# Pairwise field products of a recommender: four passes over the batch, and 448 of 780 pairs with the batch on the partitions

## The edit

The batch is taken in four passes of 1, 1, 2 and 4 tiles. The rows units cover one block of 8 fields from stage 4 and two from stage 8 (before: two from stage 16), so they hold 28 x 16 = 448 pairs instead of 20 x 16 = 320; 176 blocks of two places are left to the fields and own units, instead of 240. Transposes and most tasks of the dense layers get a bank of their own (`side`), and the folds have one bank instead of two. The product slots go from 10 to 15. The weights lie in two half rings of 2,560 columns instead of three slots of 2,560, with eight semaphores. `xt` is a ring of 16 stacks, staged gathers a ring of 24 tiles. In the two-tile pass two stages are transposed and copied together. The shares by which the sums are dealt out and the constants of the rehearsal are new.

```diff
-PASSES = ((0, 2), (2, 4), (4, 8))
+PASSES = ((0, 1), (1, 2), (2, 4), (4, 8))
+PAIRED = 2
 TURN_BANKS = 2
 TURN_SLOTS = 3
-PRODUCT_SLOTS = 10
+SUM_BANKS = 1
+PRODUCT_SLOTS = 15
 SCALAR_PAIRS = 4
-W_SLOTS = 3
-STAGED_SLOTS = 6
+W_COLUMNS = 5120
+W_LOADS = 8
+STAGED_TILES = 24
+X_STACKS = 16
 FIELD_TILES = 6
 GROUP = 32
-LATER_BLOCK = 16
-RUN = 7
+FIRST_BLOCK = 4
+LATER_BLOCK = 8
+FEW = 2
+RUN = 10
...
-MLP_PACE = 1.0
+MLP_PACE = 0.6
 GATHER_SLACK = 6000
-PACE = 1.2
-
-QUOTA = ({"scalar": 0.88, "gpsimd": 0.10, "vector": 0.02},
-         {"scalar": 0.60, "gpsimd": 0.40, "vector": 0.00},
-         {"scalar": 0.69, "gpsimd": 0.31, "vector": 0.00})
-BACKLOG = {"scalar": 17920, "gpsimd": 4500, "vector": 8000}
+PACE = 1.0
+
+QUOTA = ({"scalar": 0.78, "gpsimd": 0.00, "vector": 0.22},
+         {"scalar": 0.94, "gpsimd": 0.00, "vector": 0.06},
+         {"scalar": 0.56, "gpsimd": 0.44, "vector": 0.00},
+         {"scalar": 0.55, "gpsimd": 0.45, "vector": 0.00})
+BACKLOG = {"scalar": 8601, "gpsimd": 4218, "vector": 7680}
...
     def row_blocks(self, k):
-        return 0 if k < 4 else 1 if k < LATER_BLOCK else 2
+        return 0 if k < FIRST_BLOCK else 1 if k < LATER_BLOCK else 2
...
+        self.load_at, self.load_after = self.rings([layout.width_of(self.stages[s][1]) for s in self.loaded],
+                                                        W_COLUMNS, 2)
...
+    def rings(self, sizes, room, count):
+
+
+        at, after, ends = [], [], [0] * count
+        for n, size in enumerate(sizes):
+            pos = ends[n % count] if ends[n % count] + size <= room // count else 0
+            ends[n % count] = pos + size
+            at.append(n % count * (room // count) + pos)
+            after.append(max((j for j in range(n) if at[j] < at[n] + size and at[n] < at[j] + sizes[j]), default=None))
+        return at, after
...
             free = sum(map(slot_free, range(PRODUCT_SLOTS)))
             if sums_ready and (mode[0] == "cols" or len(sums_ready) >= RUN or free <= 1
-                               or (not unit_ok and len(sums_ready) > 1) or u == len(units)):
+                               or (not unit_ok and len(sums_ready) >= FEW) or u == len(units)):
                 return fold()
...
         uacc = ps("uacc", [P, TURN_SLOTS, TURN_BANKS, BANK])
-        zacc = ps("zacc", [P, 2, BANK])
+        zacc = ps("zacc", [P, SUM_BANKS, BANK])
+        side = ps("side", [P, 1, BANK])
...
             def take_turn(kind, n):
 
-                t = turn_of[kind, n] - TURN_SLOTS
-                if t >= 0:
-                    kind, n = turns[t]
+                if (kind, n) in side_of:
+                    before = plan.side[:side_of[kind, n]][-1:]
+                else:
+                    before = turns[:turn_of[kind, n] - TURN_SLOTS + 1][-1:] if turn_of[kind, n] >= TURN_SLOTS else []
+                for kind, n in before:
                     if kind == "unit":
                         pe.wait_ge(prod_ready, n + 1)
```

More of the change, by code:

```diff
@@ L62, in __init__ @@
         self.dense = self.rows - (self.row_tiles - 1) * P
+        assert self.dense + 16 <= P and self.tiles == 7
     def row_blocks(self, k):
-        return 0 if k < 4 else 1 if k < LATER_BLOCK else 2
+        return 0 if k < FIRST_BLOCK else 1 if k < LATER_BLOCK else 2
     def first(self, k):
@@ L150, in __init__ @@
         self.loaded = [s for s, (_, k) in enumerate(self.stages) if layout.width_of(k)]
+        self.load_at, self.load_after = self.rings([layout.width_of(self.stages[s][1]) for s in self.loaded],
+                                                        W_COLUMNS, 2)
         self.staged = [s for s, (_, k) in enumerate(self.stages) if 2 * k >= 16]
+        self.staged_at, self.staged_after = self.rings([self.tiles_of(self.stages[s][0]) for s in self.staged],
+                                                       STAGED_TILES, 1)
+        self.groups = []
+        for p in range(len(PASSES)):
+            step = 2 if p >= PAIRED and 2 * self.tiles_of(p) * P <= BANK else 1
+            self.groups += [(p, k, k + step) for k in range(0, F // 2, step)]
+        self.group_of = [g for g, (_, k0, k1) in enumerate(self.groups) for _ in range(k0, k1)]
+        self.half_stages = sum(t1 <= self.NB for _, t1 in PASSES) * (F // 2)
         width = B // HALVES
@@ L179, in __init__ @@
         self.out_by = {}
-        self.turns = []
+        self.turns, self.side = [], []
         self.slot_of, self.slot_before = {}, {}
@@ L183, in __init__, with stack @@
         self.rehearse()
+    def rings(self, sizes, room, count):
[6 more added lines that the diff above has]
+        return at, after
+    def stack(self, p, k):
+        wide = self.tiles_of(p) * P
+        before = 0 if p == len(PASSES) - 1 else PASSES[p][0] * P * X_STACKS
+        return before + k % X_STACKS * wide, wide
     def half_of(self, p):
@@ L231, in freed_by, with field_ends, region_ends @@
         return {"unit": ("product", n), "transpose": ("x_copy", n), "mlp": ("mlp_out", n)}[kind]
[L233 to L239, removed]
+    def field_ends(self, p):
+        ends = [q for q in range(p) if PASSES[q][0] < PASSES[p][1] - FIELD_TILES]
+        return self.of_stage[(max(ends) + 1) * (self.F // 2) - 1][-1] if ends else None
+    def region_ends(self, group):
+        p, k0, k1 = self.groups[group]
+        ends = []
+        if p == len(PASSES) - 1:
+            at, _ = self.stack(p, k0)
+            last, wide = self.stack(p, k1 - 1)
+            for q in range(p):
+                lo = PASSES[q][0] * P * X_STACKS
+                if lo < last + wide and at < lo + self.tiles_of(q) * P * X_STACKS:
+                    ends.append((q + 1) * (self.F // 2) - 1)
+        if k0 >= X_STACKS:
+            ends.append(p * (self.F // 2) + FIRST_BLOCK - 1)
+        return self.of_stage[max(ends)][-1] if ends else None
     def rehearse(self):
@@ L278, in turn_free, with side_free @@
             return len(self.turns) < TURN_SLOTS or have(self.freed_by(self.turns[-TURN_SLOTS]))
+        def side_free():
+            return not self.side or have(self.freed_by(self.side[-1]))
         def lag(u):
@@ L291, in z_free @@
         def z_free(u):
-            return units[u].p < 2 or have(("mlp", self.last_zt))
+            return self.half_of(units[u].p) == 0 or have(("mlp", self.last_zt))
         def sync():
             n = todo["load"]
-            if n < len(self.loaded) and (n < W_SLOTS or units_done(self.loaded[n - W_SLOTS])):
+            if n < len(self.loaded) and (self.load_after[n] is None or units_done(self.loaded[self.load_after[n]])) and (
+                    n < W_LOADS or units_done(self.loaded[n - W_LOADS])):
                 return ("load", n), *dma(475, max(400, 2.2 * layout.width_of(stages[self.loaded[n]][1])))
-            if late_loads and late_loads[0] == "w1" and n > 24:
+            if late_loads and late_loads[0] == "w1" and n > len(self.loaded) // 3:
                 return ("w1", 0), 4000, 8000
@@ L310, in gather_ok @@
             if f < 16:
-                return p < 2 or have(("product", self.of_stage[F // 2 - 1][-1]))
-            j = self.staged.index(s) - STAGED_SLOTS
-            return j < 0 or have(("transpose", self.staged[j]))
+                return self.field_ends(p) is None or have(("product", self.field_ends(p)))
+            j = self.staged_after[self.staged.index(s)]
+            return j is None or have(("transpose", self.group_of[self.staged[j]]))
         def gpsimd():
@@ L332, in scalar @@
             s = todo["x_copy"]
-            if s < len(stages) and have(("transpose", s)):
-                return ("x_copy", s), 0.83 * self.tiles_of(stages[s][0]) * P + 160, None
+            if s < len(self.groups) and have(("transpose", s)):
+                p, k0, k1 = self.groups[s]
+                return ("x_copy", s), 0.83 * (k1 - k0) * self.tiles_of(p) * P + 160, None
             n = todo["evac"]
             if n < len(self.in_bank) and all(have(("sum", u, 0)) for u in self.in_bank[n]) and (
-                    n < 2 * layout.sum_tiles or have(("mlp", self.last_h1))):
+                    self.half_of(n // layout.sum_tiles) == 0 or have(("mlp", self.last_h1))):
                 return ("evac", n), 0.83 * self.tiles_of(n // layout.sum_tiles) * P + 160, None
@@ L369, in run @@
         def run(shape, step, cost, latency):
-            extra = 0 if mode[0] == shape else 200
+            extra = 0 if mode[0] == shape else 120 if shape == "cols" else 200
             return step, cost + extra, cost + extra + latency
@@ L374, in tensor @@
             s = todo["transpose"]
-            can_transpose = s < len(stages) and have(("gather", stages[s][0], 2 * stages[s][1] + 1)) and turn_free() \
-                and s - stage_now() <= X_AHEAD and (self.region_ends(s) is None
-                                                    or have(("product", self.region_ends(s))))
+            can_transpose, early = False, 0
+            if s < len(self.groups):
+                p, k0, k1 = self.groups[s]
```

(79 more changed lines are left out.)

12 lines of the change are left out of this document (7 added, 5 removed).

## The program it belongs to

```python
e = jnp.stack([tbl_f[ids[:, f]] for f in range(40)], axis=1)     # (1024, 40, 64)
viW = jnp.einsum('bpd,pde->bpe', e[:, i_idx], W)                 # W: (780, 64, 64)
z = jnp.einsum('bpe,bpe->bp', viW, e[:, j_idx])                  # (1024, 780)
h = jnp.concatenate([z, dense_ctx], axis=1)                      # dense_ctx: (1024, 16)
h = jnp.maximum(h @ W_top1 + b_top1, 0.0)                        # 796 -> 512
h = jnp.maximum(h @ W_top2 + b_top2, 0.0)                        # 512 -> 256
y = h @ W_top3                                                   # 256 -> 1
```

## The kernel as it stood

| what | before |
| --- | --- |
| time, median of 3 (lowest to highest) | 656.07 us (655.18 to 656.64) |
| the profiled execution: its time, its span | 657.82 us, 655.8 us |
| VectorE busy | 484.1 us (74%) |
| GpSimd busy | 393.2 us (60%) |
| weight loads of TensorE | 298.6 us (46%) |
| moved by DMA | 53.38 MB, mean 81 GB/s |
| chain that ended last: TensorE, GpSimd, issue | 50%, 33%, 11% |

### Profiler output for the unedited kernel

One profiled execution on the slowest core, in us unless ns is written; L12 is line 12 of the kernel. 1 busy time (PEld: TensorE's weight loads), 2 busy tenths in 40 slices (PEclk: granted clock), 3 DMA queues, 4 the chain that ended last, 5 costly groups with the idle time before them and its releaser, 6 DMA issues.

```text
span 655.8 us, 13556 instructions
## 1 busy us (share of the span) xinstructions
PE 619.3 (94%) x3984; PEld 298.6 (46%) x3984; DVE 484.1 (74%) x471; ACT 484.4 (74%) x3755; POOL 393.2 (60%) x414
## 2 busy tenths in 40 slices
PE   0778999999979999999999999999999999999997
PEld 0334555555535555545654344433433333333355
DVE  0358888989769889979347967788889899847910
ACT  1079999899998754777439999676556698966842
POOL 5777777777787687888778877777611122202110
PEclk9789999999999999999999999999999999999999
DMA  2344444431575443511323322222212211000000
GB/s 66 70 127 137 128 148 142 121 112 36 139 237 151 133 149 96 173 29 30 81 52 82 97 76 73 78 81 44 67 65 73 72 29 54 1 1 0 1 0 1
DMA packets 21786, 53.38 MB, mean 81 GB/s; under 512 B 7729, under 2 KB 9137, under 8 KB 19794
## 3 DMA queue, kind: packets, MB, share of 16 engines
q1 hardware_dynamic: 11474, 42.02, 19.7%
q0 software_dynamic: 10240, 10.51, 8.4%
HBM read 52.50 MB, written 0.00 MB: 80 GB/s over the span
## 4 chain that ended last, share of the span: by engine, by line
PE 50%; POOL 33%; issue 11%; DMA 2%; DVE 2%; ACT 2%; DVEq 0%; POOLq 0%; ACTq 0%
POOL emb L713 16%; PE uacc L896 15%; PE uacc L886 13%; POOL staged L713 12%; PE zacc L909 11%; PE uacc L937 5%; POOL prod L724 5%; PE uacc L942 2%; DMA staged<-in_tbl,idx 2%; DVE prod L805 2%; PE uacc L890 1%; ACT prod L743 1%; PE uacc L868 1%; PE uacc L947 1%; PE uacc L929 0%
## 5 line engine op out<-in xcount | busy, mean ns | idle before, releaser
L743 ACT ACTIVATE prod<-prod 128x64 f32<-128x64 f32 x1824 | 436.5, 246 | 87.4 <-DVE prod L805 87.2
L743 ACT ACTIVATION_READ_ACCUMULATOR prod<-prod 128x1 f32 x1824 | 349.9, 192 | 0.0
L805 DVE TENSOR_TENSOR prod<-uacc,xt 128x1024 f32<-128x1024 f32 (+1 forms) x260 | 288.4, 1135 | 67.9 <-PE uacc L896 64.1
L805 DVE TENSOR_TENSOR prod<-uacc,emb 128x1024 f32<-128x1024 f32 x160 | 194.2, 1219 | 57.5 <-PE uacc L886 56.9
L896 PE MATMUL uacc<-xt,w_sb 64*128 64x256 f32 (+1 forms) x1320 | 226.8, 462 | 4.6 <-ACT xt L734 2.6
L713 POOL DMA_INDIRECT staged<-in_tbl,idx x192 | 181.5, 945 | 60.1 <-issue 52.0
L886 PE MATMUL uacc<-w_sb,xt 64*128 64x512 f32 x640 | 170.9, 615 | 5.0 <-ACT xt L734 3.1
L896 PEld LDWEIGHTS uacc<-xt,w_sb 64*128 64x128 f32 x1320 | 122.9, 188 | 108.9 <-issue 67.7
L724 POOL TENSOR_TENSOR prod<-prod 128x512 f32<-128x512 f32 x90 | 90.5, 1005 | 131.9 <-DVE prod L805 127.9
L909 PE MATMUL zacc<-prod,pick 128*32 128x256 f32 (+1 forms) x1440 | 148.8, 461 | 1.8 <-DVE prod L805 1.7
L713 POOL DMA_INDIRECT emb<-in_tbl,idx x128 | 121.1, 946 | 40.4 <-issue 35.5
(11 more groups left out here) (22 smaller groups left out, 87.6 us busy)
## 6 DMA issues: line engine op xcount, KB each, us to landing
w_sb<-in_weights SPq DMA_DIRECT2D x6, 1152.0 KB
w_sb<-in_weights SPq DMA_DIRECT2D x6, 1024.0 KB
w_sb<-in_weights SPq DMA_DIRECT2D x6, 896.0 KB
w_sb<-in_weights SPq DMA_DIRECT2D x6, 768.0 KB
w_sb<-in_weights SPq DMA_DIRECT2D x6, 640.0 KB
w_sb<-in_weights SPq DMA_DIRECT2D x3, 1280.0 KB
w_sb<-in_weights SPq DMA_DIRECT2D x6, 512.0 KB
staged<-in_tbl,idx POOLq DMA_INDIRECT x192, 2.5
```

The costliest lines, as they stand in the source:

```text
L743: last = act.activation(pv[:, j * D:(j + 1) * D], pv[:, j * D:(j + 1) * D], ACT.Copy, accum_out=zv[:, j:j + 1])
L805: dve.tensor_tensor(v, u_in, e, ALU.mult).then_inc(prod_ready, 1)
```

## On the chip

Change in run time: -1.5%.

The changed kernel takes 646.27 us (median of 4, 643.87 to 647.04) against 655.89 us before (median of 4). The ratio is 0.9847, with a 95% interval of 0.9818 to 0.9876: faster by 1.5%, or 9.6 us.

A forecast was written before the change was run, and what follows sets the result against it. The prediction took TensorE to bound the kernel, busy 619.3 of 655.8 us. From 656 us it took 24 for less TensorE work and 8 at the start, and added 8 for new waits: 632 us, range 614 to 650.

The forecast's parts named there:

- the 8 us put down for all new waits together: Whole kernel: fuller ScalarE with late product slots, four weight crossings in half rings, and single side and sum banks add 8 us.
- the cause it led with: Sums on ScalarE: it comes level with TensorE at about 588 us busy, and product slots come free later.
- not 141: Sums on ScalarE: it does 141 row units, not 114, at 16 x 0.239 us, 103 us more.
- Two gathers for a stage in place of four: Kernel start: a one-tile stage needs two gathers, not four, taking 8 us off the 16.1 us of waits.
- 26 us less group time and 24 us less busy time: TensorE: extra rows work against fewer blocks nets about 26 us less group time, some 24 of busy time.
- as forecast (68): TensorE's rows units: 8 more combinations at 8.5 us each add 68 us.
- 54 to 62: TensorE's fields units: 64 fewer blocks at 1.05 us, less 5 to 13 us given back, save 54 to 62 us.
- 32 to 39: TensorE's folds: 64 fewer blocks at 0.62 us, less 1 to 8 us given back, save 32 to 39 us.
- a block taken away from the folds saves 0.62 us: TensorE's folds: each of the 64 blocks removed was priced at the mean, 0.62 us.

## Afterwards

### Why the prediction was wrong in its size

The forecast was 632 us, 24 us less than before; the kernel took 646.3 us, 9.6 us less. The direction was right. In the profiled executions the span fell by 10.6 us. TensorE's busy time fell by 17.3 us (forecast 24), its idle time in the first 60 us by 5.3 us (forecast 8), and its idle time after that rose by 12.0 us (forecast 8). So 6.7 us are missing in the work, 2.7 at the start and 4.0 in the waits.

**The step that failed for the time is the 8 us put down for all new waits together** (the sums on ScalarE and the slots of products, the weights, the single banks), and the main cause is one collision of transfers that the forecast did not have. The 2.3 MB of weights of the dense layers go out by a rule that counts weight loads (a third of them done). In the kernel before, that was at 176 us; with four passes it fell at 103 us, in the start of the second one-tile pass. The DMA engines were full for 15 us, TensorE stood for 4.57 us and then ran at the 1.2 GHz level, which cost about 2.8 us more (an estimate from the durations of the same shapes at both levels). With these loads requested in the third pass and nothing else in the program changed, the kernel took 639.3 us: 7.0 us less by the medians, 5.8 us by the ratios. In the profiles the span fell by 7.8 us, 3.7 of idle and 4.1 of busy time; a second clock dip, ahead of the collision, is in the 4.1 too. That is about half of the shortfall.

**The new waits beside it came out at the size that was forecast, but not for the cause it led with.** With the late request TensorE idles 21.6 us after the first 60 us (637.4 - 597.9 - 17.9), where it idled 13.7 before: 7.9 us more. The forecast had named ScalarE, level with TensorE, and the product slots that come free later. But with half of ScalarE's sums left out, and the late request, the kernel took 638.1 in place of 639.3 us, though ScalarE had been busy in 259 of 260 us. That the number fits is in part luck; what makes these waits is not settled. ScalarE also had less to do than forecast: 136 units to sum (2,176 sums), not 141, and 564.7 us busy, not 588.

**The start gave less.** Two gathers for a stage in place of four were put at 8 us; TensorE's idle time in the first 60 us fell from 22.8 to 17.5 us, 5.3 us. That term was over-sized by 3.

**TensorE's work was near in its sum, not in its parts.** Forecast were 26 us less group time and 24 us less busy time; measured 19.9 and 17.3, and 21.4 us of busy time with the late request. The rows units took 68.2 us more, as forecast (68), but 3.3 us of that came with the low clock: with the late request it is 64.9. The fields saved less than forecast, 50.5 us in place of 54 to 62, and the folds more, 45.1 us in place of 32 to 39. The one-tile passes are not the reason for the fields: with three passes and the rest of the change they and the own units took 195.7 us, which is 55.3 us less than before, where 64 blocks at 1.05 us would be 67. So a block cost more once there were fewer of them (195.7/176 = 1.11 us); why is open. The transposes of x, 5.7 us dearer, were left out.

**The step whose reasoning failed without showing in the time** is that a block taken away from the folds saves 0.62 us. Four blocks run side by side in TensorE's columns, so a run of two costs 1.05 us and one of four 1.06. With 448 pairs on the kernel before, and its sums' shares adapted, folds fell from 148.8 to 133.0 us only, TensorE's busy time from 619.3 to 617.7, its idle time rose by 12.0 us, and the kernel took 667.5 us against 655.2. So moving the pairs is by itself, in the old layout and order, a loss of 12 us. The gain comes from what the forecast had taken for mere cost: the layout and the rules of the order. What made the kernel faster is fewer folds in longer runs. In the changed kernel the folds of 512 columns come in runs of 6.1 blocks, where they had 4.2 before and 3.0 with the pairs alone, and all folds take 103.7 us. With the passes of before and all the rest of the change they took 102.5 us, and the kernel 642.3 us, 25 us less than with the pairs alone. When the rules were set so that these runs shrank to 2.6 blocks, the folds took 143.7 us, and the kernel (with the late request) went from 639.3 to 674.5 us, slower than the kernel before. Which part of the change (more slots, the side bank, the rule that TensorE starts the folds with two ready and not with one) brings how much of the longer runs wasn't run one by one.

**The one-tile passes** were expected to pay. With passes of 2, 2 and 4 tiles and the rest of the change the kernel took 642.3 us: 4 us faster than with one-tile passes as built, 3 us slower than with them and the late request.

### What to carry to other kernels

Before you multiply a count by a mean, ask what the instructions share: where matmuls fill a part of the array, the price is that of a full group, and the order of the work decides how full it is. When a schedule is cut into other passes, look at every transfer whose moment is given by a count, and see what it now meets. Test a saturated engine by leaving out half of its work before you call it the limit. And when a term of a sum comes out right, check its cause as well.

### What the runs showed of the hardware

- Folds of 512 columns into 32 columns of the array: 1.05 us for two blocks in a run, 1.06 for four, 1.91 for six. By average run, a block cost 0.278 us (6.1 blocks), 0.306 (4.2), 0.377 (3.0) and 0.424 (2.6). The same 352 records took 49.0 us in long runs and 74.7 us in short ones, with a mean of 600 and 603 ns for one; the mean of an instruction doesn't show it, the busy time of the group does.
- After about 4.6 us without work in the middle of a dense stretch, the granted clock was at the 1.2 GHz level for the window of 120 to 125 us (0.50), and the rows unit took 2.08 us in place of 1.13; about 2.8 us (an estimate) came on top of the wait. A wait of 1.89 us in the first pass was followed by windows at 0.88 and 0.78; at the same place in the run with the late request the wait was 1.28 us, and the clock stayed at 1.00.
- 16 DMA engines together moved 346 to 375 GB/s at a share of about 1 (windows of 5 us).
